# The first stage of a two-layer graph attention kernel: x loaded whole, early TensorE work, the bias moved to the residual, the score row spread through memory

## What was changed

x is loaded into 16 slots of its own, in the memory that later holds the positive weights, with the quarters of the first adjacency tile between. TensorE runs nine products of a zeroed tile before the first data land. The score weights no longer wait for the bias. h stays without its bias, copied by VectorE for nine blocks and by ScalarE for seven; GpSimd adds the bias to each residual tile instead (the attention weights of a row sum to one). The 64 score transposes and 16 copies go: TensorE turns the scores twice into a few rows, VectorE copies them, and two transfers write them to memory and read them back to all partitions. The first tile's branch and sign passes, and the fourth of its presence passes, move behind the first step of the weights, and the masks of the first tiles by one step or so.

The diff, cut to its core:

```diff
-        x_in = masks[:, 1].rearrange("p a k i -> p (a k i)").bitcast(F32)[:, 0:XSLOTS * XT * D].rearrange(
-            "p (b k d) -> p b k d", b=XSLOTS, k=XT)
+
+        x_in = wts_pos[:, :, :].rearrange("p t c -> p (t c)").bitcast(F32)[:, 0:TILES * D].rearrange(
+            "p (b k d) -> p b k d", b=CHUNKS, k=XT)
...
-        neg_on_dve = (0, 3, 6)
+        neg_on_dve = (0, 1, 4)
+        h_on_dve = (1, 3, 4, 5, 8, 9, 12, 13, 14)
+
+        ROWS = 2 * QK
+        score_rows = codes[:, 0, :].bitcast(F32).rearrange("p (h f) -> p h f", h=2)
...
-            def load_x(c):
-                if c >= XSLOTS:
-                    sp.wait_ge(xT_done, c - XSLOTS + 1)
-                sp.dma_start(x_in[:, c % XSLOTS].rearrange("p (k e) d -> p k (e d)", e=2), x_chunks[c]).then_inc(
-                    x_in_landed[c % XSLOTS], 16)
-
-            load_x(0)
-            load_x(1)
-            for c in range(2, CHUNKS):
-                load_x(c)
-                if c % 3 == 2 and c // 3 < QUARTERS:
-                    q = c // 3
-                    sp.dma_start(adj_in[:, q, :], adj_v[0, 0, :, q, :]).then_inc(adj_landed[q], 16)
+            def load_x(first, last):
+                for c in range(first, last):
+                    sp.dma_start(x_in[:, c].rearrange("p (k e) d -> p k (e d)", e=2), x_chunks[c]).then_inc(
+                        x_in_landed[c], 16)
+
+            for dst, src in ((w0_sb[:, :], w0), (a12_sb[:, :], a12)):
+                sp.dma_start(dst, src).then_inc(const_in, 16)
+            load_x(0, 6)
+            for q in range(QUARTERS):
+                sp.dma_start(adj_in[:, q, :], adj_v[0, 0, :, q, :]).then_inc(adj_landed[q], 16)
+                load_x(6 + 4 * q, min(10 + 4 * q, CHUNKS))
...
+            def spread_scores(h):
+                rows = slice(h * ROWS, (h + 1) * ROWS)
+                sp.wait_ge(scores_copied, h + 1)
+                sp.dma_start(scores_dram[rows], score_rows[0:ROWS, h, :]).then_inc(scores_stored, 16)
+                sp.wait_ge(scores_stored, 16 * (h + 1))
+                sp.dma_start(s2_row[:, 2 * h * CH:2 * (h + 1) * CH],
+                             scores_dram[rows].rearrange("(o k) f -> o (k f)", o=1).to_broadcast([P, 2 * CH])).then_inc(
+                    scores_landed[h], 16)
+
+            spread_scores(0)
+            feed(0, 1)
+            spread_scores(1)
+            for q in range(1, QUARTERS):
...
-                (eye_sb[:, :], eye, eye_in), (w0_sb[:, :], w0, const_in), (a12_sb[:, :], a12, const_in),
-                (b0_sb[:, :], b0_col, const_in), (h_rhs[:, 0:D], w0t, w0t_in),
-                (b0_row[:, :], b0.to_broadcast([P, D]), bias_in), (ba_sb[:, :], ba.to_broadcast([P, 1]), bias_in),
+                (eye_sb[:, :], eye, eye_in), (h_rhs[:, 0:D], w0t, w0t_in), (b0_sb[:, :], b0_col, bias_in),
+                (ba_sb[:, :], ba.to_broadcast([P, 1]), bias_in), (b0_row[:, :], b0.to_broadcast([P, D]), bias_in),
...
-                nc.scalar.copy(xT_sb[:, c % XBUFS, :], xT_ps[c % 2]).then_inc(xT_copied, 1)
-
-            def copy_s2(c):
-                act.wait_ge(s2_done, c + 1)
-                nc.scalar.copy(s2_row[:, c * XC:(c + 1) * XC].rearrange("p (k i e) -> p k e i", k=XT // 2, e=2),
-                               s2_ps[c % 2].rearrange("p (k e i) -> p k e i", k=XT // 2, e=2)).then_inc(s2_copied, 1)
+                nc.scalar.copy(xT_sb[:, c % XBUFS, :], xT_ps[c % len(xT_ps)]).then_inc(xT_copied, 1)
+
+            def copy_h(c):
+                act.wait_ge(s12_made, c + 1)
+                nc.scalar.copy(h_all[:, c * XT:(c + 1) * XT, :].rearrange("p (n k) d -> p n k d", n=2),
+                               h_ps(c % 2)[:, :, :, 0:D]).then_inc(h_out_act, 1)
...
-            for c in range(CHUNKS):
-                copy_xT(c)
-                if c >= 4:
-                    copy_s2(c - 4)
-                if c % 3 == 0 and c >= 6:
-                    make_present(c // 3 - 2, 0)
+            for c in range(CHUNKS + 3):
+                if c < CHUNKS:
+                    copy_xT(c)
+                if c >= 3 and c - 3 not in h_on_dve:
+                    copy_h(c - 3)
+                if c in (6, 10, 14):
+                    make_present(c // 4 - 1, 0)
             nc.scalar.activation(veps[:, :], sig_bias[:, 0:1], ACT.Exp)
-            for c in range(CHUNKS - 4, CHUNKS):
-                copy_s2(c)
-
             act.wait_ge(bias_ready, 1)
             nc.scalar.activation(v[:, 0, :], s12[:, :, 1], ACT.Exp, bias=cst[:, 3:4])
             nc.scalar.activation(v[:, 1, :], s12[:, :, 1], ACT.Exp, bias=cst[:, 4:5], scale=SLOPE).then_inc(exp_out, 1)
-            act.wait_ge(s2_copied, CHUNKS)
-            make_signs(2, 0)
-            make_signs(3, 0)
...
+                ((S_, 2, 0), (S_, 3, 0), (P_, 3, 0)),
                 ((P_, 0, 1), (P_, 1, 1)), ((S_, 2, 1), (P_, 2, 1)), ((S_, 3, 1), (P_, 3, 1)),
...
+                    act.wait_ge(h_added, 1)
+                    act.wait_ge(scores_landed[1], 16)
...
+            nc.vector.memset(rep[:, :], 0.0).then_inc(dve_const, 1)
...
             def take_h(c):
                 dve.wait_ge(h_done, c + 1)
                 nc.vector.tensor_copy(
                     s12[:, c * XT:(c + 1) * XT, :].rearrange("p (n k) c -> p n k c", n=2),
                     h_ps(c % 2)[:, :, :, D:D + 2]).then_inc(s12_made, 1)
-                nc.vector.tensor_tensor(
-                    h_all[:, c * XT:(c + 1) * XT, :].rearrange("p (n k) d -> p n k d", n=2), h_ps(c % 2)[:, :, :, 0:D],
-                    b0_row[:, :].unsqueeze(1).unsqueeze(1).to_broadcast([P, 2, 2, D]), ALU.add).then_inc(h_out, 1)
+                if c in h_on_dve:
+                    nc.vector.tensor_copy(h_all[:, c * XT:(c + 1) * XT, :].rearrange("p (n k) d -> p n k d", n=2),
+                                          h_ps(c % 2)[:, :, :, 0:D]).then_inc(h_out_dve, 1)
+
+            def largest_h(c):
+                wait_h(dve, c)
+                nc.vector.tensor_reduce(chunk_max[:, c:c + 1],
+                                        h_all[:, c * XT:(c + 1) * XT, :].rearrange("p k d -> p (k d)"), AX.X, ALU.max,
+                                        apply_absolute_value=True).then_inc(hmax_in, 1)
+
+            def copy_scores(h):
+                dve.wait_ge(scores_turned, h + 1)
+                nc.vector.tensor_copy(score_rows[0:ROWS, h, :].rearrange("k (p e) -> k p e", e=2),
+                                      score_ps[h][0:ROWS, 0:2 * P].rearrange("k (e p) -> k p e", e=2)).then_inc(
+                    scores_copied, 1)
...
                 take_h(c)
-                dve.wait_ge(h_out, c + 1)
-                nc.vector.tensor_reduce(chunk_max[:, c:c + 1],
-                                        h_all[:, c * XT:(c + 1) * XT, :].rearrange("p k d -> p (k d)"), AX.X, ALU.max,
-                                        apply_absolute_value=True).then_inc(hmax_in, 1)
-                if c == 0:
-                    dve.wait_ge(s12_made, 1)
-                    dve.wait_ge(h_rhs_ready, 4)
-                    thresholds(0, XT)
-                if c in (10, 12):
-                    dve.wait_ge(h_added, 1)
-                    dve.wait_ge(s2_copied, CHUNKS // 2)
-                    half = c // 2 - 5
-                    nc.vector.tensor_scalar(edges[:, half, :], s2_row[:, half * CH:(half + 1) * CH], thr[:, 0:1],
-                                            NEG_BYTE, ALU.is_gt, ALU.add).then_inc((branch_half, branch_made)[half], 1)
-            dve.wait_ge(branch_half, 1)
-
+                if c >= 1:
+                    largest_h(c - 1)
+                if c == 7:
+                    score_constant()
+                if c == 10:
+                    copy_scores(0)
+            copy_scores(1)
+            largest_h(CHUNKS - 1)
...
             products(0)
-            thresholds(XT, TILES)
             scaled_denominators((0, 1))
             denominators((0, 1))
             row_exponents()
+            dve.wait_ge(h_added, 1)
+            dve.wait_ge(scores_landed[0], 16)
+            make_branch(0)
             for n in range(NG):
                 g = NG - 1 - n
                 if n + 1 < NG:
                     products(n + 1)
-                if n == 0:
-                    make_edges_high(0)
-                    make_codes(0)
-                if n == 2:
+                if n in (0, 2, 5):
+                    make_edges_low((0, 2, 5).index(n))
+                if n == 3:
                     make_masks(0)
-                if n in (1, 3, 6):
-                    if n > 1:
-                        make_edges_high(n // 3)
-                        make_codes(n // 3)
-                    make_branch(1 + n // 3)
-                if n in (2, 4, 7):
-                    make_edges_low((2, 4, 7).index(n) + 1)
-                if n == 5:
+                if n == 1:
+                    dve.wait_ge(scores_stored, 16 * 2)
+                if n in (1, 4, 7):
+                    make_edges_high(n // 3)
+                    make_codes(n // 3)
```

(150 more changed lines are left out.)

## The program it belongs to

```python
def layer0(x, adj):                      # a1, a2: the halves of a_vec
    h = x @ W.T + b_W                                        # 8192 x 128
    e = (h @ a1)[:, None] + (h @ a2)[None, :] + b_a[0]
    e = where(e > 0, e, 0.2 * e)
    return softmax(where(adj > 0, e, -9e15), axis=1) @ h

def layer1(X, adj):                      # the score without the leaky part
    H = X @ W_fc + b_fc
    s = (H @ w_att[:128])[:, None] + (H @ w_att[128:])[None, :] + b_att
    return softmax(where(adj > 0, s, -1e9), axis=1) @ H

x = layernorm(x + layer0(x, adj))
x = layernorm(x + layer1(x, adj))
```

## Where the time went without the edit

| | before |
|---|---|
| time, median of 3 runs | 1489.86 us (1488.16 to 1489.89) |
| the profiled execution's own time | 1489.88 us |
| its span in the profile | 1488.1 us |
| TensorE busy (matmul) | 1442.9 us, 97% |
| VectorE busy | 1222.7 us, 82% |
| ScalarE busy | 923.5 us, 62% |
| GpSimd busy | 257.3 us, 17% |
| memory traffic, mean; in the page's slices of layer 0 | 234 GB/s; 314 to 362 GB/s |

### Profiler output for the unedited kernel

One profiled execution on the slowest core, in us unless ns is written; L12 is line 12 of the kernel. 1 busy time (PEld: TensorE's weight loads), 2 busy tenths in 40 slices (PEclk: granted clock), 3 DMA queues, 4 the chain that ended last, 5 costly groups with the idle time before them and its releaser, 6 DMA issues.

```text
span 1488.1 us, 36363 instructions
## 1 busy us (share of the span) xinstructions
PE 1442.9 (97%) x12874; PEld 1269.7 (85%) x12874; DVE 1222.7 (82%) x2796; ACT 923.5 (62%) x853; POOL 257.3 (17%) x327
## 2 busy tenths in 40 slices
PE   8669999999999999999999999999999999999998
PEld 7557888888888888888888888888788888888886
DVE  5989898888888889888888888877777777777775
ACT  6999888888888888888888888863001000010000
POOL 0002121212212122121222212121110001000010
PEclk9889999999999999999999999999999999999999
DMA  8579999999999999999999999951211111111110
GB/s 274 176 244 351 338 353 345 330 353 339 337 346 314 360 329 362 340 324 357 339 345 327 352 332 350 318 152 51 64 55 56 59 53 55 55 54 58 53 55 23
DMA packets 173626, 348.85 MB, mean 234 GB/s; under 512 B 78752, under 2 KB 124448, under 8 KB 140832
## 3 DMA queue, kind: packets, MB, share of 16 engines
q1 hardware_dynamic: 172592, 348.24, 71.8%
q10 hardware_dynamic: 1008, 0.26, 0.1%
HBM read 302.32 MB, written 29.36 MB: 223 GB/s over the span
## 4 chain that ended last, share of the span: by engine, by line
PE 90%; DVE 5%; ACT 2%; DMA 1%; issue 1%; POOL 1%; ACTq 0%; DVEq 0%; POOLq 0%
PE psum L1156 57%; PE psum L1246 30%; PE psum L1171 1%; ACT present L475 1%; PE psum L1124 1%; PE psum L1209 1%; DMA adj_in<-in_adj 1%; DVE masks L789 0%; PE psum L1165 0%; DMA b_sb<-in_b_col 0%; ACT edges L483 0%; PE psum L1112 0%; DVE edges L699 0%; DVE scratch L264 0%; DVE edges L690 0%
## 5 line engine op out<-in xcount | busy, mean ns | idle before, releaser
L1156 PE MATMUL psum<-wts_neg,masks 128*128 128x258 f16 x3968 | 883.3, 274 | 0.0
L1156 PE MATMUL psum<-wts_pos,masks 128*128 128x258 f16 x3968 | 883.2, 273 | 0.0
L475 ACT ACTIVATE present<-adj_in,sig_bias 128x2048 fp8e3<-128x2048 int32 x256 | 503.9, 1991 | 3.2 <-issue 1.9
L1156 PEld LDWEIGHTS psum<-wts_pos,masks 128*128 128x128 fp8e4 x3968 | 387.4, 98 | 50.2
L1156 PEld LDWEIGHTS psum<-wts_neg,masks 128*128 128x128 fp8e4 x3968 | 386.2, 97 | 51.2
L1246 PE MATMUL psum<-s_row,masks 128*128 128x258 f16 x3584 | 412.5, 273 | 2.9 <-DVE masks L789 2.9
L1246 PEld LDWEIGHTS psum<-s_row,masks 128*128 128x128 fp8e4 x3584 | 349.7, 98 | 55.5 <-issue 3.4
L1072 POOL TENSOR_TENSOR veps<-mv,eps 128x1 f32<-128x1 f32 x128 | 152.1, 1189 | 1145.9 <-DVE mv L845 1145.9
L789 DVE TENSOR_SCALAR masks<-words 128x1024 uint16<-128x1024 uint16 x768 | 269.1, 419 | 76.0 <-DMA words<-codes 37.7
L483 ACT ACTIVATE edges<-s_row,neg_thr 128x2048 int8<-128x2048 f32 x128 | 255.1, 1994 | 54.7 <-DVE codes L704 54.7
L632 ACT ACTIVATE acc<-psum,scale_first 128x258 f32<-128x258 f32 x64 | 30.5, 477 | 402.9 <-PE psum L1246 396.4
(11 more groups left out here) (146 smaller groups left out, 884.9 us busy)
## 6 DMA issues: line engine op xcount, KB each, us to landing
adj_in<-in_adj SPq DMA_DIRECT2D x256, 1024.0 KB, 6.8
words_dram<-words SPq DMA_DIRECT2D x64, 256.0 KB, 6.2
present<-words_dram SPq DMA_DIRECT2D x64, 256.0 KB, 2.6
xh_dram<-scratch SPq DMA_DIRECT2D x64, 128.0 KB, 6.3
masks<-in_x SPq DMA_DIRECT2D x16, 256.0 KB, 4.4
x_res<-in_x SPq DMA_DIRECT2D x64, 64.0 KB, 5.8
x_res<-xh_dram SPq DMA_DIRECT2D x64, 64.0 KB, 1.8
out<-scratch SPq DMA_DIRECT2D x64, 64.0 KB, 1.6
```

What stands on the lines that cost most here:

```text
L475: nc.scalar.activation(present[:, q, :].bitcast(FLAG), adj_in[:, q, :], ACT.Sigmoid, bias=sig_bias[:, 0:1], scale=64.0, saturate=False).th ...
L1156: last = nc.tensor.matmul(acc_ps[b][kind][:, 0:COLS], stationary(masks[:, b, kind], j), wts[:, j, :], start=(n == 0), stop=(n == TILES - 1))
```

## A guess before measuring

TensorE was taken as unbroken after two tiles, leaving only the first 110 us or so. Some 12 us free there, ScalarE's 2 to 6 us kept, let TensorE start about 5 us sooner: 1484.5 us, range 1477 to 1490.

## On the chip

Run time stayed within half a per cent, up by 0.45%.

The changed kernel takes 1495.95 us (median of 5 runs, 1493.90 to 1497.96) beside 1489.89 us for the kernel before in the same runs: ratio 1.0045, 95% interval 1.0034 to 1.0056, so about 6 us slower. The profiled execution took 1494.62 us, its span 1492.8 us.

A forecast was written before the change was run, and what follows sets the result against it.

The forecast's parts named there:

- TensorE is unbroken after the first tiles, so only the time ahead of that counts: Whole kernel: TensorE multiplies almost without a gap after two tiles, so the change helps only in the first 110 us or so.
- the bias on GpSimd: Residual tiles: adding the bias there costs about 0.46 us a tile on an engine busy 17% of the span.
- The first stage, 1.33 us a block from near 5 us, ends near 28 us and 12 us come free: Stage making h: sixteen blocks at 1.33 us instead of 1.77 end near 28 us; the last h came at 41.6 before.
- 13 MB on one queue at 305 to 340 GB/s put the second half in place between 39 and 43 us: Score row's second half: turned near 29 us, stored, read back; at 305 GB/s ends near 43 us, at 340 near 39.
- ScalarE gains 2 to 6 us; the presence pass that moves behind is paid by the high halves that move ahead: Around the first sign passes: ScalarE gains 2 to 6 us; one 2 us presence pass moves behind, two 1 us halves ahead.
- VectorE may gain 9 us: Early tiles: VectorE takes on 2.3 us branch and 1.2 us mask passes, may gain 9 us; the smaller gain counts.
- The strongest way to be slower: sign passes past 50 us, 1494 us: Early transfers: two spread transfers crowd out the second adjacency tile, sign passes start past 50 us; slower had chance 0.10.
- The rival, that the moved passes cost the time: Follow-up theory: passes moved behind the first weights step, not the late second half, cost the time; no chance given.

## Afterwards

### Why the prediction was wrong

The forecast was 1484.5 us, 5 us faster, from the first stage ending some 12 us sooner and ScalarE keeping 2 to 6 us of that. The kernel took 1495.95 us instead of 1489.89, ratio 1.0045 (1.0034 to 1.0056).

The main cause is the late second half of the score row. Its 16 KB store was issued at 35.88 us, with a 2 MB readback and 1 MB of adjacency in flight, and took 7.2 us where the first store had taken 2.8: it counted as landed about 2 us after the memory had worked off those 3 MB, at 41.0 us. The 2 MB readback could be issued only then, at 43.13 us, and took another 8.8 us. ScalarE stood still for 8.24 us and started its sign passes at 51.99 us instead of 44.63. From there it works without a gap for 67 us until the first tile's accumulators are copied, and layer 0 ends 6.16 us later. With the second readback taking the first half of the row again, so that it waited for no store (the adjacency quarter behind it, all passes and bytes kept, the second half of the scores used nowhere), the sign passes started at 44.19 us and the kernel took 1490.25 us, ratio 1.0007 (0.9997 to 1.0017). The late half is thus worth some 5.7 of the 6 us.

Step by step:

- *TensorE is unbroken after the first tiles, so only the time ahead of that counts.* Right. From 200 to 900 us both kernels do 910 or 911 multiplications in every 100 us, so the bias on GpSimd shows nowhere in the time. It took 0.61 us a tile on average, not 0.46.
- *The first stage, 1.33 us a block from near 5 us, ends near 28 us and 12 us come free.* (41.6 less 28 is 13.6; the 41.6 us are moreover VectorE's last copy of h, the 28 us TensorE's end.) The price of a block was right (0.44 and 0.89 us), the start was not. TensorE's program transposes three blocks of x before the first products, and the third block landed at 10.69 us, so the products began at 11.60 us. ScalarE's exponentials behind the stage started 6.64 us sooner than before, not 12. Bringing the first products forward to 7.85 us, by moving three small loads, brought the exponentials forward by only 0.6 us: the seventh block then waited for a 1 MB adjacency quarter ahead of it.
- *13 MB on one queue at 305 to 340 GB/s put the second half in place between 39 and 43 us.* This step failed most. It added bytes, but the way through memory is a chain: the scores are turned, stored, the store must be known to have landed, and only then can the readback be issued. Between 41 and 43 us the transfers moved 34 GB/s while the store was waited for. The half was also turned only at 35 us, not near 29, since the first stage had started late. It was there at 52 us, 9 us later than the slow end of the estimate.
- *ScalarE gains 2 to 6 us; the presence pass that moves behind is paid by the high halves that move ahead.* Wrong in size, and for a second reason. Before, the sign passes of the first tile filled the time in which ScalarE now waits for VectorE's first products and exponents (1.81 and 1.26 us). They cannot do so any more, since they need a row that comes late. Between the exponentials and the first copy of accumulators lie 81.34 us instead of 67.90; the difference of 13.44 us is 8.24 + 1.81 + 1.26 us of idle time, 1.9 us of presence pass, and 0.2 us of rest. Less the 6.64 us of the earlier start that is the 6.80 us by which the first copy is late.
- *VectorE may gain 9 us.* It had no chance to: its next pass over the first tile's edges needs the signs and the fourth presence pass, and it waited 6.8 us for them, until 59.3 us.
- *The strongest way to be slower: sign passes past 50 us, 1494 us.* This is what happened, to within 2 us. Its mechanism was only half right: the spread transfers did not crowd out the adjacency tile, for which ScalarE never stood still between 52 and 119 us; the adjacency quarter and the first spread held up the second.

The rival, that the moved passes cost the time, explains why the change would not have been faster even without the late half. Without the wait, exponentials that start 7.29 us sooner than before end in a first copy only 0.88 us sooner. With the scores spread by TensorE again and the moved passes kept, the kernel took 1493.38 us, ratio 1.0030 (1.0019 to 1.0041). So the moved passes use up what the shorter first stage gives, and the late half is the loss on top. The two do not simply add: the run without the way through memory has the longer first stage again.

What stays open: what holds a small store up when it has a queue of its own. Issued by ScalarE it still took 6.2 us, and the readback behind it was issued at 41.85 instead of 43.13 us. On either queue the readback could be issued 2.1 to 2.4 us after the memory had worked off what was issued ahead of the store, be it 3 MB (until 41.0 us on one queue, 39.75 us with two) or 2 MB (until 37.0 us, readback at 39.47); so in these runs the store landed with the bytes ahead of it, wherever it stood in line. Why is not shown. The Trainium skill, in "DMA: Bandwidth & Descriptors", section "Queues, rings and completion order", says that the write which raises a semaphore lands only after every earlier write of the same DMA engine, across its queues. The 6.2 us beside 2.8 us agree with that, but no run here tells the data of the store from its semaphore.

### What to carry to other kernels

A row that goes through memory is a chain of a store, the news that it has landed, and a readback; its price is read from the stretch in which it will run, with everything in flight there, not from its bytes; here that was the time until the transfers ahead of the store were through, some 2 us more, and then the readback. Before a transfer replaces work on an engine, look for the first instruction that needs the data and for what that engine did in its waits: here passes that had filled gaps became a gap of their own. And when the start of a stage is brought forward, see which later load caps it: 3.8 us at the first product were worth 0.6 us at the end.

### What the runs showed of the hardware that was not expected

- A 16 KB store took 2.0 to 2.8 us with little in flight, 4.1 us behind 2 MB, 6.5 to 7.2 us behind 3 MB on the same queue, 6.2 us from another queue beside them, and 11.5 us behind two readbacks and an adjacency quarter (5 MB).
- TensorE's early work did not make its first transposes fast. Nine products on a zeroed tile ran from 1.06 to 5.27 us; after idle times of 0.40, 1.49 and 1.11 us four transposes took 1.09, 1.12 and 1.11 us, and 0.60 us only from 15.02 us on, while the granted clock of these windows reads 1.00 (2.4 GHz) throughout. With the bias loads moved, four took 0.66 us at 7.36 us, after 1.03 us of idle time, and 1.11 us at 15.93 us, after 2.87 us of idle time; from 16 to 18 us the granted clock there reads 0.50 (1.2 GHz). The idle time just ahead does not sort these rows, since 0.40 us stood before slow transposes and 1.03 us before fast ones; what does is open.
